# Softmax normalisation of an attention kernel taken from TensorE and VectorE to DMA and GpSimd

### What is the reference?

```python
x = x + _L0_xattn_ref(_layernorm(x), ctx, ctx, itok_q, itok_k, Wq, Wk, Wv, Wo, bo)   # with rotary positions
x = x + _L0_ffn_ref(_layernorm(x), router_w, w_in, b_in, w_out, b_out)               # 8 experts, top 2, gelu
x = x + _L1_xattn_ref(_layernorm(x), ctx, w_q, w_k, w_v, w_o)
x = x + _L1_ffn_ref(_layernorm(x), router_w, expert_bias, w1, w3, w2, sw1, sw3, sw2) # 8 experts, top 2, 2 shared
# both attentions, 16 heads of 16 features:
attn = softmax(einsum('bqhd,bkhd->bhqk', q, k) / sqrt(16))
out = einsum('bhqk,bkhd->bqhd', attn, v).reshape(B, T_q, 256) @ w_o.T
```

### Which lines change?

Before, normalisation used TensorE twice and VectorE twice per iteration: a product with a selection matrix turned U's sums so that they stood along the partitions ("R"), VectorE took reciprocals, 16 small products spread these over 32 rows per head ("D"), and VectorE multiplied U by them and by a mask of even or odd rows (C_EVEN, C_ODD). Now a DMA moves each head's row of 512 sums to a 32x16 block (S16), VectorE takes the reciprocals of the 128x16 tile, a DMA stores them to DRAM, and a further one loads each head's row broadcast to the 16 feature rows of SHARES, whose other rows stay zero from a fill at the layer's start. GpSimd multiplies U by SHARES, and in odd iterations adds the odd to the even result. The accumulator's copy in an iteration waits for the multiply of the iteration before. A loop iteration has 33 pieces instead of 34. The output projection starts once the last sums are copied and waits for ON in groups of four tiles. The zero fill of x_by_slot, one DMA before, goes as sixteen, twelve in layer 0's attention and four in layer 1's. The weights of experts 0 and 1 are issued ahead of layer 1's keys. The fill of ON's last slot and the first copy of a preset accumulator fall away.

```diff
             if kind == "loop":
                 pairs = NPAIR // 2 * len(MAXCOLS)
-                return [("M", c) for c in range(4)] + [("TR", 0)] + [("M", c) for c in range(4, 7)] + \
-                       [("D", 0)] + [("M", c) for c in range(7, pairs)]
-            return [("TR", 0), ("D", 0)] if kind == "last but one" else [("R", 0), ("D", 0)]
+                return [("M", c) for c in range(4)] + [("T", 0)] + [("M", c) for c in range(4, pairs)]
+            return [("T", 0)] if kind == "last but one" else []
...
-            return "sMsMssVM" if j in (0, 2, 3, 5, 7, 8, 10, 12) else "ssMsVsM"
+            return "sMsMssVM" if j % 2 == 0 else "ssMsVsM"
...
+            def clear_rows(n):
+                rows = SLOTS // NIT
+                sp.dma_start(xs[bass.ds(n * rows, rows), :], dram["zeros"].to_broadcast([rows, D])
+                             ).then_inc(xs_cleared, 16)
...
+            def move_sums(l, n, u):
+                sp.wait_ge(u_ready, one + l * NIT + n + 1)
+                for h in range(HG):
+                    row = 32 * h + DH * (1 - u)
+                    sp.dma_start(S16[32 * h:32 * h + 32, :], U[row:row + 1, :]).then_inc(sums_moved, 16)
+
+            def move_shares(l, n, u):
+                sp.wait_ge(r_ready, one + l * NIT + n + 1)
+                sp.dma_start(rd[u].rearrange("h (c i) -> (h c) i", i=HG * QB // 128), R16[:, :]
+                             ).then_inc(r_stored, 16)
+                sp.wait_ge(r_stored, store_start + 16 * (l * NIT + n + 1))
+                for h in range(HG):
+                    row = 32 * h + DH * u
+                    sp.dma_start(SHARES[u][row:row + DH, :],
+                                 rd[u, h:h + 1, :].to_broadcast([DH, QB])).then_inc(shares_moved, 16)
...
-                    sp.dma_start(xs, dram["zeros"].to_broadcast([SLOTS, D])).then_inc(xs_cleared, 16)
-                with sp.Fori(3, NIT) as n:
-                    sp.wait_ge(row_ready, l * ROWS_LAYER + ROWS_HEAD + ROWS_LOOP * (n - 3) + 1)
-                    load_q(l, n % 4, n // 4, n % 4)
-                    load_nm(l, n - 2, (n - 2) % 4)
+                with sp.Fori(2, NIT // 2) as i:
+                    for v in range(2):
+                        n = 2 * i + v
+                        sp.wait_ge(row_ready, l * ROWS_LAYER + ROWS_HEAD + ROWS_LOOP * (n - 3) + 1)
+                        load_q(l, n % 4, n // 4, n % 4)
+                        move_sums(l, n - 4, v)
+                        load_nm(l, n - 2, (n - 2) % 4)
+                        move_shares(l, n - 4, v)
+                        if l == 0:
+                            clear_rows(n)
...
             attention(0)
-            sp.wait_ge(s_ready, EXP_LAYER)
-            wait_stored("k1", 4)
+            for u in range(2):
+                expert_weights(u, u)
             load_k(1)
-            sp.wait_ge(pv_done, two + PV_LAYER)
-            expert_weights()
+            with sp.Fori(1, E0 // 2) as pair:
+                for u in range(2):
+                    expert_weights(2 * pair + u, u)
...
-                if what in ("R", "TR"):
-                    for qt in range(QB // 128):
-                        last = nc.tensor.matmul(ps[:, bank, 128 + HG * qt:128 + HG * qt + HG],
-                                                U[:, 128 * qt:128 * qt + 128], pick[:, odd, :], start=True,
-                                                stop=True)
-                elif what == "D":
-                    for qt in range(QB // 128):
-                        for h in range(HG):
-                            last = nc.tensor.matmul(ps[32 * h:32 * h + 32, bank, 128 * qt:128 * qt + 128],
-                                                    R16[:, qt, h:h + 1].to_broadcast([128, 32]), ident[:, :],
-                                                    start=True, stop=True, tile_position=(0, 32 * h))
...
-                pe.wait_ge(odd_added, one + (l + 1) * (NIT // 2 + 1))
+                pe.wait_ge(u_ready, one + (l + 1) * NIT)
                 for t in range(NT):
+                    if t % 4 == 0:
+                        pe.wait_ge(odd_added, one + l * (NIT // 2) + (t // 4 + 1) * (NG // 2))
...
-                act.wait_ge(on_ready, one + l * (NIT + 1) + it)
+                act.wait_ge(u_scaled, one + l * NIT + n)
                 nc.scalar.activation(U[:, :], ps[:, ACC, :], ACT.Copy).then_inc(u_ready, 1)
...
+            def scale_sums(l, n, u, slot):
+                pool.wait_ge(shares_moved, 64 * (l * NIT + n + 1))
+                if u == 0:
+                    nc.gpsimd.tensor_tensor(ON[:, slot, :], U[:, :], SHARES[u][:, :], ALU.mult).then_inc(u_scaled, 1)
+                else:
+                    nc.gpsimd.tensor_tensor(ODD[:, :], U[:, :], SHARES[u][:, :], ALU.mult).then_inc(u_scaled, 1)
+                    pool.wait_ge(u_scaled, one + l * NIT + n + 1)
+                    nc.gpsimd.tensor_tensor(ON[:, slot, :], ON[:, slot, :], ODD[:, :], ALU.add).then_inc(odd_added, 1)
...
-                    nc.vector.scalar_tensor_tensor(dst, U[:, :], rows, ps[:, bank, :], ALU.mult,
-                                                   ALU.mult).then_inc(row_taken, 1)
...
+            def shares(l, n):
+                dve.wait_ge(sums_moved, 64 * (l * NIT + n + 1))
+                dve.wait_ge(r_stored, store_start + 16 * (l * NIT + n))
+                nc.vector.reciprocal(R16[:, :], S16[:, :]).then_inc(r_ready, 1)
...
+                        row_piece(l, it, first + ROWS_LOOP * it + k, row_bank(u, k), what, c)
+                        if k == 16 and with_shares:
+                            shares(l, it - 1)
```

More of the change, by code:

```diff
@@ L82 @@
 TWO_PI_PARTS = (6.28125, 0.0019350051879882812, 3.0199159819e-07)
-C_FREQ, C_HALFPI, C_EPS, C_EVEN, C_ODD = range(5)
+C_FREQ, C_HALFPI, C_EPS = range(3)
 def build(nc, dram, out):
@@ L115, in build @@
     ident = keep.take("ident", [128, 128], f32)
-    pick = keep.take("pick", [128, 2, HG], f32)
     const = keep.take("const", [128, 8], f32)
@@ L174, in build @@
     U = r.take("U", [128, QB], f32)
+    SHARES = [place(parts_end - (4 + v) * 4 * QB, f"SHARES{v}", [128, QB], f32) for v in range(2)]
     r.at = parts_end
-    R16 = r.take("R16", [128, QB // 128, HG], f32)
+    S16 = r.take("S16", [128, HG * QB // 128], f32)
+    R16 = r.take("R16", [128, HG * QB // 128], f32)
     NM = r.take("NM", [NPAIR, 2, 128], f32r)
@@ L256, in build @@
         qd = [nc.dram_tensor(f"q_parts{l}", [2, D, T], f32).ap() for l in range(2)]
+        rd = nc.dram_tensor("reciprocals", [2, HG, QB], f32).ap()
         pos_loaded = [sem("pos_loaded_k"), sem("pos_loaded_q")]
@@ L284, in build @@
         odd_added = sem("odd_added")
-        s_ready, exp_done, vg_ready, pv_done, acc_set, u_ready, on_ready = (
-            sem("s_ready"), sem("exp_done"), sem("vg_ready"), sem("pv_done"), sem("acc_set"),
-            sem("u_ready"), sem("on_ready"))
+        s_ready, exp_done, vg_ready, pv_done, u_ready, u_scaled = (
+            sem("s_ready"), sem("exp_done"), sem("vg_ready"), sem("pv_done"), sem("u_ready"),
+            sem("u_scaled"))
+        sums_moved, r_ready, r_stored, shares_moved, shares_zeroed = (
+            sem("sums_moved"), sem("r_ready"), sem("r_stored"), sem("shares_moved"), sem("shares_zeroed"))
         o_ready, o_taken, bias_added = sem("o_ready"), sem("o_taken"), sem("bias_added")
@@ L345, in row_pieces @@
                 pairs = NPAIR // 2 * len(MAXCOLS)
-                return [("M", c) for c in range(4)] + [("TR", 0)] + [("M", c) for c in range(4, 7)] + \
-                       [("D", 0)] + [("M", c) for c in range(7, pairs)]
-            return [("TR", 0), ("D", 0)] if kind == "last but one" else [("R", 0), ("D", 0)]
+                return [("M", c) for c in range(4)] + [("T", 0)] + [("M", c) for c in range(4, pairs)]
+            return [("T", 0)] if kind == "last but one" else []
         ROWS_HEAD = NPAIR + 1 + NPAIR
         ROWS_LOOP = len(row_pieces("loop"))
-        TR_AT = row_pieces("loop").index(("TR", 0))
-        ROWS_LAYER = ROWS_HEAD + (NIT - 2) * ROWS_LOOP + 6
+        T_AT = row_pieces("loop").index(("T", 0))
+        ROWS_LAYER = ROWS_HEAD + (NIT - 2) * ROWS_LOOP + 1
         HEADS = HG * KT
@@ L357, in build, with row_bank @@
         ACC = 3
-        assert ROWS_LOOP % 2 == 0
-        def row_bank(k):
-            return 4 + 2 * (k % 2)
+        def row_bank(u, k):
+            return 4 + 2 * ((u * ROWS_LOOP + k) % 2)
         TAIL_ROWS = 7
@@ L502, in expert_weights @@
[L502 to L516, removed]
+                sp.wait_ge(shares_zeroed, 2 * (l + 1))
@@ new lines, in attention @@
+                sp.wait_ge(row_ready, l * ROWS_LAYER + ROWS_HEAD + 1)
+                load_q(l, 3, 0, 3)
+                load_nm(l, 1, 1)
+                with sp.Fori(2, NIT // 2) as i:
[8 more added lines that the diff above has]
+                            clear_rows(n)
@@ new lines, in attention @@
+                for n in range(NIT, NIT + 2):
+                    move_sums(l, n - 4, n % 2)
```

(155 more changed lines are left out.)

15 lines of the change are left out of this document (3 added, 12 removed).

### Where does the old version spend its time?

The page is one execution under the profiler, slowest core; times in us unless marked ns, Lnnn a source line. Parts: engine busy times, 40 slices in busy tenths (PEclk is TensorE's granted clock), DMA queues, the critical chain, the costliest instruction groups (busy, mean ns, idle before and its releaser), DMA issues.

```text
span 2272.6 us, 37602 instructions
## 1 busy us (share of the span) xinstructions
PE 1909.4 (84%) x13100; PEld 1149.2 (51%) x13100; DVE 1600.2 (70%) x2300; ACT 1189.5 (52%) x2211; POOL 448.2 (20%) x399
## 2 busy tenths in 40 slices
PE   7568798989898879998889898888888699888880
PEld 3244333333333268886543333333333699788880
DVE  8477688788888055556878878888861665788882
ACT  4204577777777922222057777777777211344440
POOL 0420000000000005542200000000000204355545
PEclk9757899999999979998579999999999799999995
DMA  6695100000000080000300000000002205111113
GB/s 167 198 137 68 28 16 8 16 8 15 8 15 1 6 110 19 28 0 7 97 8 16 8 15 8 15 8 15 8 2 97 73 8 180 33 45 46 46 37 115
DMA packets 68953, 98.79 MB, mean 43 GB/s; under 512 B 10138, under 2 KB 47906, under 8 KB 68706
## 3 DMA queue, kind: packets, MB, share of 16 engines
q1 hardware_dynamic: 65762, 88.74, 16.7%
q0 software_dynamic: 3072, 8.39, 1.1%
HBM read 66.74 MB, written 33.31 MB: 44 GB/s over the span
## 4 chain that ended last, share of the span: by engine, by line
PE 55%; DVE 17%; issue 16%; POOL 6%; ACT 4%; DMA 2%; SPq 0%; DVEq 0%; POOLq 0%; ACTq 0%
PE ps L691 17%; PE ps L727 12%; PE ps L665 9%; DVE MXC L1450 8%; PE ps L827 4%; PE ps L828 4%; PE ps L829 4%; DVE VHH L1687 3%; ACT PR L1030 3%; POOL HL L1294 3%; DVE M L1489 2%; PE ps L680 2%; PE ps L656 2%; DMA KSTK<-k_parts 1%; POOL YG L1343 1%
## 5 line engine op out<-in xcount | busy, mean ns | idle before, releaser
L1030 ACT ACTIVATE PR<-ps 128x512 f32<-128x512 f32 (+1 forms) x1664 | 877.4, 614 | 302.4 <-PE ps L727 302.1
L1450 DVE TENSOR_REDUCE MXC<-ps 128x2 f32<-128x800 f32 (+1 forms) x896 | 842.9, 988 | 152.4 <-PE ps L665 149.5
L665 PE MATMUL ps<-KSTK,QST 62*128 62x400 f32 (+1 forms) x1792 | 404.2, 409 | 113.0 <-DVE MXC L1450 112.9
L727 PE MATMUL ps<-QST,KSTK 64*128 64x512 f32 (+1 forms) x1664 | 472.4, 420 | 14.3 <-issue 7.3
L691 PE MATMUL ps<-PR,VG 128*32 128x512 f32 (+1 forms) x3328 | 451.6, 615 | 15.0 <-ACT PR L1030 9.8
L665 PEld LDWEIGHTS ps<-KSTK,QST 62*128 62x128 f32 x1792 | 194.2, 187 | 402.3 <-DVE MXC L1450 354.3
L727 PEld LDWEIGHTS ps<-QST,KSTK 64*128 64x128 f32 (+1 forms) x1664 | 222.2, 184 | 197.1 <-ACT PR L1030 166.0
L1231 POOL COPY VG<-V 128x768 f32 (+1 forms) x64 | 32.0, 529 | 850.2 <-PE ps L691 850.2
L827 PE MATMUL ps<-VXH,VWH 128*128 128x256 f32 x624 | 177.7, 285 | 9.3 <-DVE VHF L1682 5.1
L828 PE MATMUL ps<-VXL,VWH 128*128 128x256 f32 x624 | 178.3, 286 | 0.0
L829 PE MATMUL ps<-VXH,VWL 128*128 128x256 f32 x624 | 177.8, 285 | 0.0
(11 more groups left out here) (188 smaller groups left out, 2603.9 us busy)
## 6 DMA issues: line engine op xcount, KB each, us to landing
QST<-q_parts SPq DMA_DIRECT2D x192, 64.0 KB
RES<-in_w SPq DMA_DIRECT2D x24, 512.0 KB, 10.1
q_parts<-PARTS SPq DMA_DIRECT2D x16, 512.0 KB, 3.6
k_parts<-PARTS SPq DMA_DIRECT2D x16, 401.0 KB, 3.4
x_by_slot<-in_zeros SPq DMA_DIRECT2D x1, 5888.0 KB, 91.4
XROWS<-x_by_slot SPq DMA_DIRECT2D x23, 256.0 KB, 2.7
y_by_slot<-YROWS SPq DMA_DIRECT2D x23, 256.0 KB, 2.1
KSTK<-k_parts SPq DMA_DIRECT2D x6, 800.5 KB
```

What stands on the lines that cost most here:

```text
L665: last = nc.tensor.matmul(ps[:, bank + odd_head, 0:w], QST[row:row + NROWS, kq * (HG // 2) + h, 128 * qt:128 * qt + 128], KSTK[row:row + N ...
L727: nc.tensor.matmul(ps[0:KROWS[j], score_bank(tail, c), :], KSTK[row:row + NROWS + 2, head, 128 * j:128 * j + KROWS[j]], QST[row:row + NROW ...
L1030: nc.scalar.activation(PR[p_slot(u, j, h // 2)][0:rows, h % 2, :], ps[0:rows, score_bank(tail, HG * j + h), :], ACT.Exp, scale=DH ** -0.5) ...
L1450: nc.vector.reduce_max(MXC[:, :, pair, ch], ps[:, bank:bank + 2, 0:MAXCOLS[ch][1]], AX.X).then_inc(row_taken, 1)
```

### How long did it take before?

| what | value |
|---|---|
| median of 3 runs | 2271.65 us (2265.66 to 2272.48) |
| the profiled execution's own time | 2274.39 us |
| its span in the profile | 2272.6 us |
| granted TensorE clock, mean | 0.919 of full speed |
| TensorE matmul busy | 1909.4 us (84%) |
| TensorE weight load busy | 1149.2 us (51%) |
| VectorE busy | 1600.2 us (70%) |
| ScalarE busy | 1189.5 us (52%) |
| GpSimd busy | 448.2 us (20%) |
| chain that ended last, by engine | PE 55%, DVE 17%, issue 16%, POOL 6%, ACT 4%, DMA 2% |
| exponentials, 128x512 | x1664, 877.4 us busy, 614 ns mean |
| maxima reductions, 128x800 | x896, 842.9 us busy, 988 ns mean |
| zero fill of x_by_slot | one transfer of 5888 KB, 91.4 us to landing |

### What was expected?

The prediction took TensorE and VectorE to bind each other in the attention loop. Its terms, 49 + 12 + 8 + 3.5 + 2 = 75 us saved, gave 2197 us, range 2178 to 2225.

### Did it help?

Run time went down by 4.3%.

| | before | after |
|---|---|---|
| median, us | 2272.07 (2265.66 to 2273.59, 4 runs) | 2172.68 (2171.06 to 2181.35, 4 runs) |
| ratio | | 0.9566, 95% interval 0.9545 to 0.9587 |
| span of the profiled execution, us | 2272.6 | 2169.7 |
| granted TensorE clock, mean | 0.919 | 0.928 |

A forecast was written before the change was run, and what follows sets the result against it.

The forecast's parts named there:

- largest term: Attention loop iterations, 14 per layer: 37.86 us falls to 36.1 us, 1.75 us less, 28 times: 49 us.
- TensorE and VectorE bind each other: Attention loop iteration: TensorE fills two banks with a maxima piece, VectorE reduces them, and ScalarE has time left.
- The zero fill: Start of layer 0's attention: the fill goes as one piece per iteration, which saves 12 us, once.
- the projection: End of each attention: twelve of sixteen projection tiles no longer wait for the last normalisation; 4 us per layer.
- the weights: First experts' weights no longer behind layer 1's keys; ScalarE waited 7.53 us, router product hides half: 3.5 us.
- Layer 1's end: End of layer 1's attention: the projection hides the longer chain of transfers, 4 us back as in layer 0.
- the last two iterations: Last two iterations of the attention: a gain of about 2 us in the sum.
- The new chain off the path: Loop iteration: move, reciprocal, store, load and multiply fit in 36 us, ending at about 25.
- The way to a slower kernel: Round doesn't fit; VectorE or ScalarE waits 5 us in each of 28 iterations, near 2335 us; slower 0.04.

### Why was the prediction too low?

The kernel went from 2272.07 to 2172.68 us, 99 us, where 75 us were forecast and the range ended at 2178. The direction came out; the sum was low, by 12 us in its largest term and by 8 us in one that it didn't have.

**Main cause.** In a loop iteration of the attention TensorE's program had two groups of small products for the normalisation, about 1 us each: four of 128x4 behind the transpose and sixteen of 32x128 some microseconds later. TensorE runs in order, and scores, weighing and maxima pieces stood behind them. With these products alone put back into the changed kernel it took 2234.9 us, 61 us more (this and the next differences are from the ratios to the kernel before as measured beside each; the plain medians give 62), and its iterations 38.0 to 38.2 us, as in the kernel before. With VectorE's 128x512 multiply alone put back it took 2178.5 us, 5 us more, and iterations of 36.12 us. With both put back as a piece of their own in the old order it took 2234.5 us. So about 61 of the 99 us are TensorE's small products.

**The step that failed.** The forecast took 37.86 us for the old iteration and 36.1 for the new one, 1.75 us less, 28 times, 49 us. Both were mis-sized, and both towards too small a saving. 37.86 us was read off a single iteration, while they take 37.8 and 38.1 us in turn. The mean over the twelve iterations that follow the second is 38.08 us in layer 0 and 38.10 in layer 1, with one of 39.4 us in each. The new iteration, which was added up from the pace of the maxima pieces, came to 35.92 us, 0.18 less than forecast. The saving is 2.18 us, 2.06 without the two iterations of 39.4, so the term is 61 us for 28 iterations and not 49. The forecast also said that TensorE and VectorE bind each other. The runs show the binding on one side only: of VectorE's 0.74 us of multiply 0.2 us reach the iteration, of TensorE's 2.03 us about all do (1.98 us, without the iterations of 39 us and more).

**The first iteration of each layer** wasn't in the forecast. Iterations 0 and 1 of layer 1, where no zero fill runs, went from 84.07 to 75.73 us, 8.3 us less where 2 x 2.18 were to be expected, so 4 us per layer stand on top. In the first 10 us of that attention the granted clock was 0.50 (1.2 GHz) before and 0.68 after the change, in the next 10 us 0.71 before and 1.00 after. At the lower clock the two groups of small products took 1.71 and 1.70 us, instead of 0.95 and 1.08 in a later iteration. The runs with parts put back split this roughly, as they do the same work as the changed kernel in these two iterations but for the part named. They took 78.0 us with only the zero fill of layer 0 whole again and 78.1 with only VectorE's multiply back, both with a clock of 0.50 in the first 10 us; 81.9 with TensorE's products back and 84.0 with both back, as in the kernel before. So about 2 of the 8.3 us come from the clock, which happened to rise earlier in the changed kernel's trace and not because the products were gone, and 4 to 6 us go with the products. That is one trace of each.

**The zero fill** was put at 12 us. As one transfer of 5888 KB it held back the query and maxima transfers issued behind it on the same queue, and TensorE waited 7.3 us for iteration 1's maxima in the kernel before. Between the traces layer 0's first two iterations gained 21.4 us and layer 1's 8.3, which leaves 13 us. With the fill whole again in the changed kernel, the time was 2196.0 us, 19 us more (23 by the plain medians), and the first two iterations took 18.4 us more: iteration 0's work is done earlier there, but iteration 1 can't begin before about 240 us in either, when its maxima have come through, and TensorE waits 15 us for them. So the 13 us are what is left once the shorter iterations are counted first; what the fill costs depends on what is ahead of it. By the Trainium skill, "DMA: Bandwidth & Descriptors", section "Queues, rings and completion order", the descriptors of one queue are consumed in ring order on each DMA engine; the trace fits that, as the fill landed at 236.9 us and TensorE went on at 240.5, but it doesn't show it apart from a later issue: the 4 KB transfers were issued 32 us later than without the fill ahead of them.

**The end of layer 0's attention** was forecast at 4 us for the projection and 3.5 for the weights. From the last copy of the sums to the first expert product it went from 48.37 to 38.71 us, 9.7 us. The projection's early start gave 6.6 us, since the next normalisation begins 17.7 us after the copy instead of 24.3; the rest is the weights, for which the first expert product came 4.0 us after the router product's end before and 1.2 us after the change. These two parts were read from the traces and not tested apart. Layer 1's end gave 4.6 us for 4 forecast, and the last two iterations 2.75 us per layer where 1 was forecast: they too have no products of the normalisation any more, and ran at 25.0 to 25.7 us each against 26.4 to 27.0.

**The new chain off the path** was forecast at 25 us in an iteration of 36 and took 22.7. The way to a slower kernel, 5 us of waiting per iteration, did not come: in none of the loop iterations did VectorE's reciprocal wait for the moved sums or the copy of the accumulator for GpSimd.

The terms as measured, 61 for the iterations, 8 on top in the first ones, 13 for the fill, 5.5 for the last two, 14.2 for the two ends and 1.6 between, less 0.4 at the start, give 102.9 us between the traces. Those of 1 to 3 us are no firmer than one trace is: from layer 0's last copy of the sums to layer 1's first score product it is 343.0 us in the changed kernel and 346.1 with the fill whole, where the work is the same.

### What carries over to other kernels?

Small matmuls that only rearrange or broadcast a few numbers cost this loop, which TensorE bound, their full time, while most of VectorE's multiply vanished in its waits; to know which of two nearly full engines binds, put each one's work back alone. A mean over many iterations, not one of them, is the base to subtract from. A large transfer that nobody needs soon belongs in pieces between the small ones that somebody does need, and not ahead of them on their queue.

### What was not expected of the hardware?

In single iterations TensorE's granted clock fell although TensorE had been no more idle than in the others. Windows of the kernel with the zero fill whole, in layer 1, far from the fill:

```profile
1514.00:1524.00 10.00, 9.78 (x41) 4.07 (x40) 5.24 (x7) 5.17 (x11) 1.90 (x4) 0.55 0.12 32
1524.00:1534.00 10.00, 8.67 (x60) 3.30 (x62) 8.12 (x10) 7.59 (x15) 0.00 (x0) 0.94 0.00 1
```

That iteration took 40.17 us against 35.9 around it; in the 10 us before these windows the clock was 1.00 and TensorE busy for 8.65 us, as in steady iterations. The kernel before had one of 39.4 us in each layer, at a clock of 0.83 in its first 10 us, the changed kernel's profiled execution none. With the products put back there were three, with products and multiply back four, with the multiply alone back none, with the fill whole two. What makes the clock fall there stays open.

VectorE's tiny operations of the last normalisation are slow while GpSimd subtracts the shared experts' weights. The timeline of the kernel after at layer 1's end:

```profile
1664.77 13.28 POOL L1350 TENSOR_TENSOR VWL<-SRAW,VWH 128x3072 fp32r<-128x3072 f32 x2 [5.13 <-ACT VWH L1165]
1664.80 6.68 DVE L1450 TENSOR_SCALAR norm<-norm 128x16 f32<-128x16 f32 x1
1671.51 6.58 DVE L1451 TENSOR_TENSOR norm<-stats 128x16 f32<-128x16 f32 x1
```

The same two operations take 0.17 and 0.18 us at layer 0's end. Each here ends with one of GpSimd's two. It is not the change's doing: in the kernel before two such operations took 5.62 and 6.56 us at the same place. By the Trainium skill, "SBUF — State Buffer", section "SBUF: two separate sides", VectorE and GpSimd share a port pair, which a GpSimd operation or one of VectorE with two SBUF inputs or in a two-port mode holds for a whole instruction while the other waits; the trace agrees. In the loop the new GpSimd multiplies of 1.3 us did no such harm: VectorE's reductions, which read PSUM, kept their mean of 988 ns.
